# Second layer of a gated cross-attention kernel: one planned order, and values in fp32r highs and rests

### What does this kernel compute?

```python
x = x + jnp.tanh(g_xattn[0]) * _L0_xattn_ref(_layernorm(x), ctx, ctx, ...)     # 32 heads of 16, 8 groups, mask
x = x + jnp.tanh(g_ffn[0]) * _L0_ffn_ref(_layernorm(x), ...)                   # dense + LoRA
x = x + jnp.tanh(g_xattn[1]) * _L1_xattn_ref(_layernorm(x), ctx, Wq, Wk, Wv, Wo)
x = x + jnp.tanh(g_ffn[1]) * _L1_ffn_ref(_layernorm(x), route_w, A, Bw)        # 8 experts, top 1

def _L1_xattn_ref(latents, context, Wq, Wk, Wv, Wo):      # the part that changes: 16 heads of 96, 4 groups
    hidden = jnp.concatenate([context, latents], axis=1)
    q = (latents @ Wq.T).reshape(b, q_len, H, HD)
    k = (hidden @ Wk.T).reshape(b, s_len, KV, HD)
    v = (hidden @ Wv.T).reshape(b, s_len, KV, HD)
    ...
    scores = jnp.einsum('bkgqd,bksd->bkgqs', q, k) * scale
    attn = jax.nn.softmax(scores, axis=-1)
    out = jnp.einsum('bkgqs,bksd->bkgqd', attn, v)
    ...
    return out @ Wo.T
```

### Which lines change?

The loop over batches and its fixed order of items go. A class `Order1` and a function `second_layer` make one list of steps for all 4 batches and 16 groups, and each engine runs through it.

- Keys, queries and values are split into an fp32r high (ScalarE) and an fp32r rest (VectorE). The parts of one fp32 item stand together between two tiles' products; maxima are put where a bank is free, and those of the next group are finished before the last but one tile of a window.
- The items of the next batch's first group, its layer norm and its values stand in the windows of the batch before, and the rest of a batch in the windows of the next.
- The exponential is written to one buffer, `PT1`. GpSimd copies it to the highs `PH1`, VectorE subtracts to get the rests `PL1`. The product with the values is V high x P high, V rest x P high and V high x P rest, all fp32r.
- The query and output weights are loaded for one group at a time.

```diff
+class Order1(Order):
+    BANKS = 2
...
+    def beside(G):
...
+        if G + 1 < NG:
+            put(0, ("Q", G + 1, 0))
+            put(1, ("Q", G + 1, 1), ("K", G + 1, 0))
...
+            for c in range(1, 5):
+                put(1 + c, ("K", G + 1, c))
+        if G >= 1:
+            for n in range(4):
+                put(7 + n, *[("R", G - 1)] * (n == 0), ("Y", G - 1, 2 * n), ("Y", G - 1, 2 * n + 1))
...
+        if g == 0:
+            for n, t in enumerate(range(QT + 9 if b == 0 else 11, NT)):
+                put(7 + n, ("V", b, t))
+            if b >= 1:
+                put(12, ("var", b - 1, 1), ("root", b - 1, 1))
+                put(13, ("xn", b - 1, 1))
+                put(14, ("TX", b - 1, 1, 0), ("TX", b - 1, 1, 1))
+        if g == 1 and b >= 1:
+            put(7, ("H", b - 1, 0))
+            put(9, ("H", b - 1, 1))
+            put(11, ("WT", b - 1))
+            put(12, ("Z", b - 1, 0))
+            put(13, ("Z", b - 1, 1), ("out", b - 1))
+        if g == G1 - 2 and b + 1 < B:
+            put(10, ("ctx", b + 1), ("var", b + 1, 0), ("root", b + 1, 0))
+            put(11, ("xn", b + 1, 0))
+            put(12, ("TX", b + 1, 0, 0), ("TX", b + 1, 0, 1))
+        if g == G1 - 1 and b + 1 < B:
+            for t in range(11):
+                put(4 + t, ("V", b + 1, t))
+        return at
+
+    def window(G):
+        extra = beside(G)
+        for t in range(NT):
+            m = G * NT + t
+            if t == 0 and G >= 1:
+                o.other(("copyout", G - 1))
+            if t == NT - 2 and G + 1 < NG:
+                while o.closed < G + 2:
+                    o.piece(late=True)
+            o.piece()
+            o.other(("PL", m))
+            if m + 1 < NG * NT:
+                o.other(("ST", m + 1, 0))
+                o.piece()
+                o.other(("ST", m + 1, 1))
+                o.other(("exp", m + 1))
+                o.other(("PH", m + 1))
+            o.piece()
+            for step in extra.get(t, []):
...
+            o.piece()
+            o.other(("PVh", m))
+            o.piece()
+            o.other(("PVl", m))
+            o.piece()
...
@@ (GpSimd)
+                if kind == "PH":
+                    m = step[1]
+                    w = KT1[m % T1][1]
+                    pool.wait_ge(exp1_done, m + 1)
...
+                    nc.gpsimd.tensor_copy(PH1[0:w, m % 2, :], PT1[0:w, :]).then_inc(p1_hi, 1)
...
@@ (TensorE)
-                    mm = te.matmul(PS[0:D1 + 1, 6 + h, :], V1[0:w, t, g, :], PT[0:w, n % 2, h * BANK:(h + 1) * BANK],
-                                   start=(t == 0), stop=(t == T1 - 1))
...
+                elif kind == "PVh":
...
+                    for h in range(2):
+                        p = PH1[0:w, m % 2, h * BANK:(h + 1) * BANK]
+                        te.matmul(PS[0:D1 + 1, 6 + h, :], V1H[0:w, t, g, :], p, start=(t == 0), stop=False)
+                        te.matmul(PS[0:D1, 6 + h, :], V1L[0:w, t, g, :], p, start=False, stop=False)
+                elif kind == "PVl":
...
+                    for h in range(2):
+                        mm = te.matmul(PS[0:D1 + 1, 6 + h, :], V1H[0:w, t, g, :], PL1[0:w, m % 2, h * BANK:(h + 1) * BANK],
+                                       start=False, stop=(t == T1 - 1))
+                    mm.then_inc(pv1_done, 1)
...
@@ (ScalarE)
-                    if n >= 2:
-                        ae.wait_ge(pv1_done, after(b, NP1, n - 1))
-                    ae.activation(PT[0:w, n % 2, :], PS[0:w, 2 + 2 * (n % 2):4 + 2 * (n % 2), :].rearrange("p a n -> p (a n)"),
...
+                    if m >= 1:
+                        ae.wait_ge(p1_lo, m)
+                    ae.activation(PT1[0:w, :], PS[0:w, 2 + 2 * (m % 2):4 + 2 * (m % 2), :].rearrange("p a n -> p (a n)"),
...
@@ (VectorE)
+                elif kind == "PL":
+                    m = step[1]
+                    w = KT1[m % T1][1]
+                    ve.wait_ge(p1_hi, m + 1)
+                    if m >= 2:
+                        ve.wait_ge(pv1_done, m - 1)
+                    ve.tensor_tensor(PL1[0:w, m % 2, :], PT1[0:w, :], PH1[0:w, m % 2, :].bitcast(F32), ALU.subtract
+                                     ).then_inc(p1_lo, 1)
```

More of the change, by code:

```diff
@@ L105, in piece @@
                 return False
-            if min(self.free[h] for h in range(3) if h != self.held) > self.pe + .05:
+            if min(self.free[h] for h in range(self.BANKS) if h != self.held) > self.pe + .05:
                 return False
@@ L270, in first_layer, with count, part, bank_free @@
     return o
+class Order1(Order):
+    BANKS = 2
+    PE = {"TX": .6, "V": 1.25, "K": .71, "Q": .83, "S": .21, "M": .25, "R": 1.0, "Y": .9, "H": 1.1, "WT": .5,
+          "Z": .9, "ST": .72, "PH": 0., "PVh": .95, "PVl": .5}
+    DVE = {"S": .66, "M": .75, "V": .6, "K": .6, "Q": .7, "R": .4, "Y": .8, "H": 2.6, "Z": .8, "PL": 1.25, "var": 2.0,
+           "xn": 1.5, "rowmax": .3}
+    ACT = {"TX": .7, "WT": .5}
+    PARTS = {"V": 2, "K": 4, "Q": 4}
+    def count(self, step):
+        return self.PARTS.get(step[0], 1)
+    def part(self, step, i):
+        super().part(step, i)
+        if step[0] in ("V", "K", "Q") and i == self.count(step) - 1:
+            self.dve += .5
+            self.free[self.bank[step]] += .5
+            self.stack_at[step] = self.free[self.bank[step]]
+    def bank_free(self):
+        return min(self.free[h] for h in range(self.BANKS) if h != self.held) <= self.pe + .05
+    def piece(self, late=False):
+        G, i = divmod(self.next_piece, self.NS + 1)
+        c = min(i // (self.NS // 4), 3)
+        if G >= self.B * self.G0 or ("K", G, c + 1) not in self.stack_at:
+            return False
+        if not late:
+            if self.pe < self.stack_at["K", G, c + 1]:
+                return False
+            if not self.bank_free():
+                return False
+        if i < self.NS:
+            self.part(("S", G, i), 0)
+            if i == self.NS - 1:
+                self.other(("rowmax", G))
+        else:
+            if not late and self.dve + .1 > self.pe:
+                return False
+            self.part(("M", G), 0)
+            self.other(("mrow", G))
+            self.closed = G + 1
+        self.next_piece += 1
+        return True
@@ new lines, in second_layer, with start_up, put, tail @@
+def second_layer(B, G1, NT, NS, QT):
+    o = Order1(B, G1, NT, NS)
+    NG = B * G1
+    ROWS = NS // 4
+    def start_up():
+        for step in (("var", 0, 0), ("root", 0, 0), ("xn", 0, 0)):
+            o.other(step)
+        for t in range(QT, QT + 3):
+            o.item(("V", 0, t))
+        o.item(("TX", 0, 0, 0))
+        o.item(("TX", 0, 0, 1))
+        for i in range(2):
+            o.item(("Q", 0, i))
+        o.other(("wq", 1))
+        for c in range(5):
+            o.item(("K", 0, c))
+            for _ in range(3):
+                o.piece()
+        for t in [*range(QT), *range(QT + 3, QT + 9)]:
+            o.item(("V", 0, t))
+            for _ in range(4):
+                o.piece()
+        while o.closed == 0:
+            o.piece(late=True)
+    def beside(G):
+        b, g = divmod(G, G1)
+        at = {}
+        def put(n, *steps):
+            at.setdefault(n, []).extend(steps)
+        if G + 1 < NG:
+            put(0, ("Q", G + 1, 0))
+            put(1, ("Q", G + 1, 1), ("K", G + 1, 0))
+            if G + 2 < NG:
+                put(1, ("wq", G + 2))
+            for c in range(1, 5):
[3 more added lines that the diff above has]
+                put(7 + n, *[("R", G - 1)] * (n == 0), ("Y", G - 1, 2 * n), ("Y", G - 1, 2 * n + 1))
+            put(10, ("wo", G))
+        if g == 0:
[27 more added lines that the diff above has]
+                while o.closed < G + 2:
+                    o.piece(late=True)
+            o.piece()
[8 more added lines that the diff above has]
+            for step in extra.get(t, []):
+                if step[0] in RING:
+                    o.item(step)
+                else:
+                    o.other(step)
+            o.pe += .3
+            o.piece()
+            o.other(("PVh", m))
+            o.piece()
+            o.other(("PVl", m))
+            o.piece()
+    def tail():
+        b, G = B - 1, NG - 1
+        o.other(("copyout", G))
+        o.item(("R", G))
+        for i in range(ROWS):
+            o.item(("Y", G, i))
+        for step in (("var", b, 1), ("root", b, 1), ("xn", b, 1)):
+            o.other(step)
+        for step in (("TX", b, 1, 0), ("TX", b, 1, 1), ("H", b, 0), ("H", b, 1), ("WT", b), ("Z", b, 0), ("Z", b, 1)):
+            o.item(step)
+        o.other(("out", b))
+    start_up()
+    for step in (("ST", 0, 0), ("ST", 0, 1), ("exp", 0), ("PH", 0)):
+        o.other(step)
+    for G in range(NG):
+        window(G)
+    tail()
+    return o
@@ L525, in flamingo_kernel @@
[L525 to L546, removed]
@@ L569, in copy_out1 @@
[L569 to L575, removed]
+        T1 = len(KT1)
+        order1 = second_layer(B, G1, T1, NS, QT)
```

(237 more changed lines are left out.)

446 lines of the change are left out of this document (146 added, 300 removed).

### What does the profiler show before the change?

The page is one execution under the profiler, slowest core; times in us unless marked ns, Lnnn a source line. Parts: engine busy times, 40 slices in busy tenths (PEclk is TensorE's granted clock), DMA queues, the critical chain, the costliest instruction groups (busy, mean ns, idle before and its releaser), DMA issues.

```text
span 2746.6 us, 34450 instructions
## 1 busy us (share of the span) xinstructions
PE 2639.1 (96%) x12312; PEld 1359.2 (49%) x12312; DVE 1276.6 (46%) x3311; ACT 870.9 (32%) x1036; POOL 53.8 (2%) x121
## 2 busy tenths in 40 slices
PE   7899999999999999799999999999999999999998
PEld 4344433443344333356555556555555655555564
DVE  5656776677666774134333243432243341442332
ACT  1444444444444445312222212222122222122221
POOL 3000000000000000000000000000000000000000
PEclk8899999999999999899999999999999999999998
DMA  4130300030003000020010000010100010100000
GB/s 156 39 97 9 93 9 1 4 96 10 1 4 94 13 1 1 17 84 1 12 53 8 11 22 1 12 60 1 32 1 12 1 60 1 31 1 12 12 0 8
DMA packets 36580, 74.10 MB, mean 27 GB/s; under 512 B 13107, under 2 KB 18227, under 8 KB 36407
## 3 DMA queue, kind: packets, MB, share of 16 engines
q1 hardware_dynamic: 29382, 36.29, 5.3%
q0 software_dynamic: 7024, 35.54, 4.2%
HBM read 53.31 MB, written 2.10 MB: 20 GB/s over the span
## 4 chain that ended last, share of the span: by engine, by line
PE 71%; DVE 2%; issue 1%; ACT 1%; DMA 0%; DVEq 0%; ACTq 0%
PE PS L991 15%; PE PS L938 7%; PE PS L919 6%; PE PS L965 5%; PE PS L951 4%; PE PS L978 4%; PE PS L979 4%; PE PS L980 4%; PE PS L944 4%; PE PS L892 4%; PE PS L876 3%; PE PS L877 3%; PE PS L810 3%; PE PS L960 1%; PE PS L835 1%
## 5 line engine op out<-in xcount | busy, mean ns | idle before, releaser
L1255 DVE CUSTOM_DVE_ANT_0 junk<-PS,mq 128x400 bf16<-128x400 f32 (+1 forms) x1024 | 557.7, 573 | 226.7 <-PE PS L810 217.9
L1112 ACT ACTIVATE PT<-PS 128x1024 f32<-128x1024 f32 (+1 forms) x416 | 425.1, 1024 | 507.8 <-PE PS L877 507.5
L991 PE MATMUL PS<-PT,V 128*97 128x512 f32 (+1 forms) x960 | 469.1, 594 | 0.0
L1165 ACT ACTIVATE PT<-PS 128x1024 f32<-128x1024 f32 (+1 forms) x240 | 245.7, 1024 | 662.7 <-PE PS L980 661.3
L1353 DVE TENSOR_REDUCE pm<-PS 128x1 f32<-128x466 f32 x512 | 325.2, 642 | 167.1 <-PE PS L951 166.1
L810 PE MATMUL PS<-KX,QX 96*128 96x400 bf16 (+1 forms) x1024 | 329.9, 342 | 12.3 <-DVE RC L1279 6.4
L876 PE MATMUL PS<-QX,KX 98*128 98x512 bf16 (+1 forms) x832 | 323.0, 388 | 7.2 <-DMA QX<-NMT 7.2
L877 PE MATMUL PS<-mT,identb 128*128 128x512 bf16 (+1 forms) x832 | 321.5, 386 | 0.0
L892 PE MATMUL PS<-PT,VX 128*32 128x256 f32 (+1 forms) x3328 | 270.5, 397 | 15.7 <-ACT OS L1119 8.1
L951 PE MATMUL PS<-K1H,Q1H 96*128 96x466 f32 x512 | 275.8, 550 | 10.1 <-DVE Q1L L1349 10.1
L978 PE MATMUL PS<-Q1H,K1H 98*128 98x512 f32 (+1 forms) x480 | 255.5, 532 | 0.0
(11 more groups left out here) (143 smaller groups left out, 2172.6 us busy)
## 6 DMA issues: line engine op xcount, KB each, us to landing
C<-in_ctxT POOLq DMA_DIRECT2D x7, 3202.0 KB, 12.0
Wo<-in_wo POOLq DMA_DIRECT2D x16, 768.0 KB, 6.2
KX<-KS SPq DMA_DIRECT2D x192, 50.0 KB, 2.2
QX<-QS SPq DMA_DIRECT2D x192, 32.0 KB, 2.0
Wq<-in_wq SPq DMA_DIRECT2D x1, 3072.0 KB, 21.2
C<-in_ctxT SPq DMA_DIRECT2D x3, 800.0 KB, 12.1
out_x<-X SPq DMA_DIRECT2D x8, 256.0 KB, 2.7
X<-in_x SPq DMA_DIRECT2D x1, 1536.0 KB, 7.1
```

What stands on the lines that cost most here:

```text
L991: mm = te.matmul(PS[0:D1 + 1, 6 + h, :], V1[0:w, t, g, :], PT[0:w, n % 2, h * BANK:(h + 1) * BANK], start=(t == 0), stop=(t == T1 - 1))
L1112: ae.activation(PT[0:w, m % 2, :], PS[0:w, 2 + 2 * (m % 2):4 + 2 * (m % 2), :].rearrange("p a n -> p (a n)"), ACT.Exp, scale=D0 ** -0.5).t ...
L1255: ve.tensor_tensor_reduce(junk[:, bank_of[step], 0:w], PS[:, bank(step), 0:w], mq[:, row % QT, s:s + w], 1.0, MASKED, ALU.add, ALU.max, pm ...
```

### How long did it take before?

| | before |
|---|---|
| time, median of 3 runs | 2747.41 us (2743.3 to 2752.63) |
| the profiled execution's own time | 2748.63 us |
| its span in the trace | 2746.6 us |
| granted TensorE clock, mean | 0.973 |
| TensorE (PE) busy | 2639.1 us, 96% |
| VectorE (DVE) busy | 1276.6 us, 46% |
| ScalarE (ACT) busy | 870.9 us, 32% |
| GpSimd (POOL) busy | 53.8 us, 2% |

### What did the forecast say?

The second layer was taken as bound by TensorE. 77 + 25 - 64 gives 38 us; with maxima filling some light tiles, 55 us came off 2,747, so 2,692 us was forecast, range 2,630 to 2,750.

### What happened to the run time?

New time over old: 1.0156, so slower.

The changed kernel takes 2788.97 us (median of 4 runs, 2787.39 to 2793.58) against 2745.61 us for the kernel before beside it: 1.0156 times the time, 95% interval 1.0133 to 1.018. It is slower by 43 us; 2,692 us had been forecast.

What follows compares the result with a forecast made beforehand.

Steps and rivals of the forecast that it cites:

- The values' product in fp32r saves 77 us of TensorE.: Second layer's attention tiles: six fp32r products (1.40 us) replace four fp32 passes (1.72 us), 0.32 us less in 240 tiles, 77 us.
- The new order hides waits at a batch's ends, 25 us.: Early maxima and next batch's items inside the last group's tiles remove waits (queries' rests 10.1 us, layer norm, others): 25 us.
- The ring of exponential, copy and subtraction, with one buffer for the exponential, costs 64 us in light tiles: Ring takes 4 to 5 us a tile; about ten light tiles a batch wait some 1.6 us each, 64 us in all.
- 17 us were taken back for maxima that fill such tiles: Since maxima fill some light tiles, the summed gain of 38 us was raised to 55 us.
- VectorE's fuller queue may delay maxima too, but the mean tile has nearly 6 us of TensorE's work.: Second layer's tiles: possible delay of maxima by VectorE's queue, set against the mean tile's TensorE work; no cost given.
- the forecast's case for a loss: Ring takes 6.5 us a tile, VectorE's order included; 240 tiles last 1,560 us, kernel ends near 2,800 us; slower: chance 0.11.

### Why was the prediction wrong?

The forecast was 2,692 us, a gain; the kernel became slower by 43 us. Its steps, one by one:

- **The values' product in fp32r saves 77 us of TensorE.** Right. Every product is counted at its back-to-back distance at full clock (what a start comes later than that is a wait). By this count the second layer holds 1481 us of work before and 1405 us after, 76 us less; in the changed kernel too the values' products of 512 columns follow each other after 0.23 us where nothing holds them and the clock is full.
- **The new order hides waits at a batch's ends, 25 us.** Wrong as a net gain. With the new order and the old fp32 values the kernel took 2750.5 us, 1.0012 of before (0.9996 to 1.0028). From the first scores of the second layer on it waited 22 us less, but ahead of them 26 us instead of 8; in all 86 us of waits instead of 90. In the changed kernel the part ahead of the first scores waits 32 us.
- **The ring of exponential, copy and subtraction, with one buffer for the exponential, costs 64 us in light tiles** (those with little beside scores and values), of which 17 us were taken back for maxima that fill such tiles. The mechanism is there, but a turn takes 3.62 us and not 4 to 5, against 2.8 us of TensorE's work. The values' products wait 45 us instead of 5, near the 47 us that were left, and that is partly luck: in place of forty waits of 1.6 us there are many short ones, and TensorE's records show 30 waits for the copy, 11.5 us in all, with 1.6 us as the longest. A second exponential buffer alone took off 23 us (2765.9 us).
- **"VectorE's fuller queue may delay maxima too, but the mean tile has nearly 6 us of TensorE's work."** This is the step that failed: the effect was named and given no price, because an average over the tile was set against it. VectorE's load in the second layer does fit into the time (it is busy 833 of 1640 us), but its order does not. The subtraction, 1.22 us in each of 240 tiles, stands in the queue ahead of the reductions that free the two PSUM banks, which the products for the row maxima share with all fp32 blocks (the products in fp32 for keys, queries, values and output). Where maxima had filled both banks, the next block waited 0.8 us on average, 63 us in 78 places, against 8 us before. In all, blocks wait 118 us after and 58 us before, counted from the first scores on; 32 and 18 us of that are products at the lower clock.

So 76 us of saved work met 123 us of added waits: 55 us of blocks behind a maximum, 40 us of the values' products, 24 us ahead of the first scores, and 4 us of others. The sum is 47 us, against 45 us by the two spans. Of the 123 us, 20 us are what products took longer where TensorE's granted clock was 1.2 instead of 2.4 GHz; the forecast had no term for that. The clock is not the main loss: with most of the subtraction left out, the kernel took 96 us less, and only 8 us of these are products that ran at the higher clock instead.

The main cause of the slowdown is thus VectorE's subtraction in front of the reductions that free the two banks; the single exponential buffer comes second. Three runs show it. With the subtraction cut to 64 of 1,024 columns, TensorE's products unchanged, the kernel took 2692.6 us, 96 us less than as changed, and blocks behind a maximum waited 1 us in all instead of 63. With all of the computation kept, but the subtraction on GpSimd and two exponential buffers, it took 2730.7 us, 0.9943 of before; the second buffer accounts for 23 of these 58 us. With the subtraction left where it is and no maximum placed between a tile's scores and its block, the blocks' waits fell to 62 us, but the maxima waited 20 us more, as VectorE was late there instead, and the scores lost 9 us, most of it to a lower granted clock (0.960); 2760.5 us were reached.

The run with the narrow subtraction ended where the forecast had put the change. That is no proof of the forecast's terms: there the saving of 76 us met neither the ring's cost nor the gain of the order that had been forecast, and the waits from the first scores on (82 us) were as many as before, those ahead of them 24 us more. It is luck as well that the changed kernel's 2789 us lie near the 2,800 us of the forecast's case for a loss: that case had a ring of 6.5 us a tile set the pace, but the ring turns in 3.62 us where the tile is light, and a second buffer brought 23 us.

The forecast had the subtraction at 1.3 us, and it took 1.22 us; its length was not the fault. The Trainium skill, page "VectorE: DVE Perf Modes", section "The perf-mode tier table", says that an fp32 `tensor_tensor` runs at one element a cycle, and gives 2293 ns for 2,048 elements. The trace is near that, with 1217 ns for half as many. What the subtraction holds up is read from the order of the queue.

What stays open: the narrow subtraction frees VectorE's queue and shortens the ring at once, so its 96 us are parted only by who waits. The values' products wait 28 us less and the blocks 70 us less; 62 of the 70 us stood behind a maximum, and the other 8 are about what the lower clock costs less there. With the second buffer alone the blocks still wait 113 us, so that their part does not come from the ring's one buffer.

### What carries over to other kernels?

When work is taken off the bound engine and handed to one that empties PSUM, the question is not whether that engine has time on average, but what stands behind the new instruction in its queue. With two banks in turn, 1.2 us in front of the reductions that free them took back some 62 of the 76 us that the products saved; price such an instruction once for each place where a bank is awaited. Put it on an engine that frees no bank: on GpSimd, with a second buffer for the exponential, the change turned from 43 us of loss into 15 us of gain. In a chain over three engines, look for the buffer that ties its ends together; a second one brought 23 us here.

### What did the runs show of the hardware?

The same subtraction of 128 x 1,024 in fp32 took 1217 ns on VectorE and 2375 ns on GpSimd, while GpSimd's copy of that size took 1042 ns. The Trainium skill, page "GPSIMD Engine Reference", section "Elementwise — side-by-side cycle accounting", has an fp32 `tensor_tensor` of 2,048 elements at 1.96 times VectorE's time; here it is 2375 / 1217 = 1.95 times. VectorE's reductions, which read PSUM, took 641 ns in the run with GpSimd's subtractions, as long as without them (638 ns).

Not everything on VectorE went unhindered. The layer norm's scaling (128 x 512 in fp32, read from SBUF and written to it) took 941 ns there on average, 544 ns in the changed kernel. The mean hides three of 16: they took 2.66 us each, the others 0.54 us. Each of the three began as a subtraction began on GpSimd, and lasted some 0.3 us longer than it:

```profile
1703.42 3.12 DVE L1447 TENSOR_SCALAR XN<-X,mv,rstd 128x512 f32<-128x512 f32 x2
1703.88 2.38 POOL L908 TENSOR_TENSOR PL<-PT,PH 128x1024 fp32r<-128x1024 f32 x1 [0.21 <-POOL PH L900]
```

The first scaling of each such pair ran beside GpSimd's copy for some 0.25 us and took 0.55 us all the same. What holds the second one was not tested. The three cost VectorE some 6 us in all.
